# Column maxima of the quantised layers read from operands turned whole by TensorE, and clamps side by side

**Profile.** One profiled execution on the slowest core, in us unless ns is written; L12 is line 12 of the kernel. 1 busy time (PEld: TensorE's weight loads), 2 busy tenths in 40 slices (PEclk: granted clock), 3 DMA queues, 4 the chain that ended last, 5 costly groups with the idle time before them and its releaser, 6 DMA issues.

```text
span 2147.8 us, 27439 instructions
## 1 busy us (share of the span) xinstructions
PE 1999.5 (93%) x9745; PEld 1646.1 (77%) x9752; DVE 1332.1 (62%) x2816; ACT 799.7 (37%) x1740; POOL 669.7 (31%) x548
## 2 busy tenths in 40 slices
PE   7699999999999999935599999999999899999997
PEld 6578888888888888834478787788877688888886
DVE  5567777777777777788654344634355655554556
ACT  4344444444444444425323232222323333333331
POOL 1211112222111111102303332233203476677772
PEclk9899999999999999977699999999999999999999
DMA  4100000000000000030202210131112011111101
GB/s 174 46 26 14 13 14 12 13 12 13 12 13 12 13 12 1 1 117 1 89 0 72 86 59 21 59 79 59 27 63 79 0 40 59 60 59 60 59 20 40
DMA packets 63960, 86.58 MB, mean 40 GB/s; under 512 B 16129, under 2 KB 28289, under 8 KB 63873
## 3 DMA queue, kind: packets, MB, share of 16 engines
q1 hardware_dynamic: 50560, 82.27, 11.2%
q10 hardware_dynamic: 13312, 3.15, 0.9%
HBM read 78.07 MB, written 4.19 MB: 38 GB/s over the span
## 4 chain that ended last, share of the span: by engine, by line
PE 42%; DVE 6%; POOL 1%; ACT 1%; issue 1%; ACTq 0%; DMA 0%; SPq 0%; POOLq 0%; DVEq 0%
PE ring_bank L91 12%; PE ring_bank L93 12%; PE ring_bank L92 12%; PE side_bank L93 2%; PE side_bank L92 2%; PE side_bank L91 2%; DVE ring_bank L2041 1%; DVE late_amax L1865 1%; PE side_bank L1527 1%; DVE h_lo L2043 0%; ACT h_hi L1781 0%; DVE res L2061 0%; DVE sum_x L2082 0%; PE side_bank L1477 0%; DVE norm_out_stats L2065 0%
## 5 line engine op out<-in xcount | busy, mean ns | idle before, releaser
L867 POOL TENSOR_TENSOR qrot_swapped<-qrot_swapped,sin 128x512 f32<-128x512 f32 x32 | 41.5, 1297 | 588.8 <-DVE qrot_swapped L757 588.8
L2061 DVE SCALAR_TENSOR_TENSOR res<-ring_bank,weight,res 128x512 f32<-128x512 f32 x128 | 92.1, 748 | 202.7 <-PE ring_bank L93 202.6
L91 PE MATMUL ring_bank<-hi_down,h_hi 128*128 128x512 f32 x512 | 201.4, 393 | 6.5 <-DVE h_lo L2043 6.5
L93 PE MATMUL ring_bank<-hi_down,h_lo 128*128 128x512 f32 x512 | 200.4, 391 | 0.0
L686 ACT ACTIVATE probs<-score_bank,neg_max 128x512 f32<-128x512 f32 (+3 forms) x256 | 132.7, 526 | 175.7 <-DVE neg_max L774 175.7
L2184 POOL TENSOR_TENSOR lo_gate<-raw_gate,hi_gate 128x512 fp32r<-128x512 f32 x36 | 46.9, 1303 | 403.3 <-ACT hi_gate L1694 401.2
L91 PE MATMUL ring_bank<-xt_hi,hi_gate 128*128 128x512 f32 x372 | 150.9, 406 | 0.0
L2041 DVE TENSOR_TENSOR ring_bank<-ring_bank,silu 128x512 f32<-128x512 f32 x72 | 50.1, 696 | 156.8 <-ACT silu L1779 156.7
L92 PE MATMUL ring_bank<-xt_lo,hi_gate 128*128 128x512 f32 x372 | 146.9, 395 | 0.0
L93 PE MATMUL ring_bank<-xt_hi,lo_gate 128*128 128x512 f32 x372 | 146.6, 394 | 0.0
L1779 ACT ACTIVATE silu<-ring_bank 128x512 f32<-128x512 f32 x72 | 43.1, 598 | 251.7 <-PE ring_bank L93 228.6
(11 more groups left out here) (428 smaller groups left out, 5753.1 us busy)
## 6 DMA issues: line engine op xcount, KB each, us to landing
raw_gate<-in_w_g SPq DMA_DIRECT2D x16, 1024.0 KB, 5.3
raw_up<-in_w_u SPq DMA_DIRECT2D x16, 1024.0 KB, 7.5
raw_down<-in_w_d SPq DMA_DIRECT2D x16, 1024.0 KB, 5.2
res<-in_x SPq DMA_DIRECT2D x4, 1024.0 KB, 8.2
raw_o<-in_w_o_t SPq DMA_DIRECT2D x8, 512.0 KB, 3.8
out_y<-res SPq DMA_DIRECT2D x8, 512.0 KB, 3.3
x_t<-in_x_t SPq DMA_DIRECT2D x3, 1024.0 KB, 5.8
raw_q<-in_wq_nope SPq DMA_DIRECT2D x8, 384.0 KB, 3.2
```

The lines of the kernel that those rows point to most:

```text
L91: nc.tensor.matmul(out, w_hi, x_hi, start=start, stop=False)
L93: return nc.tensor.matmul(out, w_lo, x_hi, start=False, stop=stop)
L867: nc.gpsimd.tensor_tensor(rot_swapped[:], rot_swapped[:], g.sin[:], ALU.mult).then_inc(rope_swapped, 1)
L2061: nc.vector.scalar_tensor_tensor(row, down[t][:], weight[:, u * QB + t, e:e + 1], row, ALU.mult, ALU.add).then_inc(down_added, 1)
```

**Timings so far.**

| what | value |
|---|---|
| time, median of 3 | 2143.81 us (2143.75 to 2147.21) |
| the profiled execution: own time, span of its profile | 2149.71 us, 2147.8 us |
| mean granted TensorE clock of the core | 0.967 |
| busy share of the span: PE, DVE, ACT, POOL | 93%, 62%, 37%, 31% |
| last matmul of attention starts, first transpose of the expert stage starts | 929.02 us, 1040.17 us |
| granted clock 900 to 929, 938 to 948, 972 to 977, 1000 to 1015 us | 1.00, 0.50, 1.00, 0.50 |

**Computes.**

```python
def _smooth_quant_linear(x, w):            # x: [T, D], w: [O, D]
    amax_x = jnp.max(jnp.abs(x), axis=0)   # column maxima
    amax_w = jnp.max(jnp.abs(w), axis=0)
    s = jnp.sqrt(jnp.maximum(amax_x, EPS) / jnp.maximum(amax_w, EPS))
    s = jnp.maximum(s, EPS)
    xs = x / s
    ws = w * s
    x_scale = jnp.maximum(jnp.max(jnp.abs(xs), axis=-1, keepdims=True), EPS) / QMAX
    w_scale = jnp.maximum(jnp.max(jnp.abs(ws), axis=-1, keepdims=True), EPS) / QMAX
    x_q = jnp.clip(jnp.round(xs / x_scale), -QMAX, QMAX)
    w_q = jnp.clip(jnp.round(ws / w_scale), -QMAX, QMAX)
    return x_q @ w_q.T * x_scale * w_scale.T

def _expert_forward(xe, guw, dw):          # guw: [512, 512], dw: [512, 256]
    h = _smooth_quant_linear(xe, guw)
    gate, up = jnp.split(h, 2, axis=-1)
    a = jax.nn.silu(gate) * up
    return _smooth_quant_linear(a, dw)

x = _layernorm(x + attention(x))
x = _layernorm(x + _L0_xattn_ref(x, fside_BxS2xS2_0, ctx_1024))   # one expert per batch
x = _layernorm(x + experts(x))
```

**Modification.** The tensor `amax` and its strided reductions go. In the first layer TensorE transposes all 16 blocks of an operand (4 row tiles by 4 column blocks of 128x128) into four banks, one per column block, in the order w of batch 0, x of batch 0, w of batch 1, x of batch 1 (`TOPS`), with two sets of four banks in turn; VectorE takes the absolute maximum of each bank. The down weights (`w2`) are turned by TensorE behind those, and their maxima read after the factors of the first layer are made, ahead of the scaling of x. In the second layer both gated operands are multiplied first, turned, and their maxima read. ScalarE now applies the first layer norm to all sixteen row tiles, instead of VectorE to four and ScalarE to twelve. The clamps follow one another. In the second layer the turned rounded w go to banks k + 2 (`turn_bank`), without the wait for ScalarE's read of x.

```diff
--- before.py
+++ after.py
@@ -938,7 +938,6 @@
         w2 = m.sb("w2_rows", [P, U, KD, INNER])
         hidden = m.sb("hidden", [P, U, QB, D])
         gated = m.sb("gated", [P, U, QB, INNER])
-        amax = m.sb("amax", [P, U, 2, D])
         w_row = m.sb("w_s_row", [P, U, D])
         quant_t = m.sb("quantised_t", [P, U, 2, KD, D], BF16)
         top = m.sb("top", [P, U, 2, KD])
@@ -958,7 +957,8 @@
         def sems(name):
             return [m.sem(f"{name}{u}") for u in both]
 
-        w1_in, w2_in, amax_ready, top_mm = sems("w1_in"), sems("w2_in"), sems("amax_ready"), sems("top_mm")
+        w1_in, w2_in, gated_ready = sems("w1_in"), sems("w2_in"), sems("gated_ready")
+        top_mm, top_read = m.sem("top_mm"), m.sem("top_read")
         spread_mm, row_copied, w_scaled = sems("spread_mm"), sems("row_copied"), sems("w_scaled")
         per_ready, x_rounded, w_rounded, clamped = sems("per_ready"), sems("x_rounded"), sems("w_rounded"), sems("clamped")
         qturn_mm, turn_read = sems("qturn_mm"), (sems("x_turn_read"), sems("w_turn_read"))
@@ -981,6 +981,12 @@
         def reads_before(c, i):
             return TURNS // 2 * c + KD * i
 
+        TOPS = ((0, 1), (0, 0), (1, 1), (1, 0))
+
+        def turn_bank(u, i, side, k):
+
+            return bank[u][k + (KD // 2 if i and side else 0)]
+
         @block.sync
         def _(sp):
             def load(c, w, sem, name, u):
@@ -1002,10 +1008,11 @@
                     row = g.res[:, t, :]
                     last = nc.scalar.activation(row, row, ACT.Identity, bias=shift[:, t:t + 1],
                                                 scale=norm[2][:, t:t + 1])
-                    if (t + 1) % QB == 0:
+                    if t == tiles[-1]:
                         last.then_inc(normed_act, 1)
 
-            normalise(1, range(QB, NT))
+            for b in range(B):
+                normalise(1, range(b * QB, b * QB + QB))
             for i, w, n in LINEARS:
                 width = n * P
 
@@ -1022,7 +1029,7 @@
 
                     for k in range(n):
                         act.wait_ge(qturn_mm[u], turns_before(c, i, side) + k + 1)
-                        nc.scalar.activation(quant_t[:, u, side, k, :], bank[u][k][:], ACT.Identity,
+                        nc.scalar.activation(quant_t[:, u, side, k, :], turn_bank(u, i, side, k)[:], ACT.Identity,
                                              bias=round_bias[:, 1:2]).then_inc(turn_read[side][u], 1)
 
                 for u in both:
@@ -1057,7 +1064,6 @@
                                                ALU.mult).then_inc(factors_ready, 1)
                 return norm_apply(nc, norm, lambda t: g.res[:, t, :], range(n_first))
 
-            start.link(normalise(QB, NT))
             chain = start
 
             def tile(t, n=1):
@@ -1066,34 +1072,32 @@
             def source(u, i):
                 return gated[:, u] if i else tile(u * QB, QB)
 
-            def largest(w, u, width):
-
-                dve.wait_ge((w2_in if w is w2 else w1_in)[u], 16 * (c + 1))
-                nc.vector.tensor_reduce(amax[:, u, 1, 0:width], w[:, u].rearrange("p t k -> p k t"), AX_X,
-                                        ALU.max, apply_absolute_value=True).then_inc(amax_ready[u], 1)
-
-            for u in both:
-                largest(w1, u, D)
+            def top_of(u, side, k, data, count):
+
+                dve.wait_ge(top_mm, count)
+                return nc.vector.tensor_reduce(top[:, u, side, k:k + 1], data, AX_X, ALU.max, apply_absolute_value=True)
+
+            norm_factors(nc, start, norm, NT)
+            nc.vector.scalar_tensor_tensor(shift[:], norm[1][:, :, 0], -1.0, norm[2][:], ALU.mult,
+                                           ALU.mult).then_inc(factors_ready, 1)
             for i, w, n in LINEARS:
                 width = n * P
 
-                for u in both:
-                    if i == 1:
+                if i == 0:
+                    for at, (u, side) in enumerate(TOPS):
+                        for k in range(KD):
+                            last = top_of(u, side, k, bank[at % 2][k][:], KD * at + k + 1).then_inc(top_read, 1)
+                    dve.wait_ge(top_read, KD * len(TOPS))
+                else:
+                    for u in both:
                         dve.wait_ge(silu_done[u], c + 1)
-                        chain.link(nc.vector.tensor_tensor(gated[:, u], gated[:, u], hidden[:, u, :, INNER:],
-                                                           ALU.mult))
-                    elif u == 0:
-                        dve.wait_ge(normed_act, 2 * c + 1)
-                        nc.vector.memset(norm[5][:, 0:1], 0.0)
-                    nc.vector.tensor_reduce(amax[:, u, 0, 0:width], source(u, i).rearrange("p t k -> p k t"), AX_X,
-                                            ALU.max, apply_absolute_value=True).then_inc(amax_ready[u], 1)
-                for u in both:
-                    dve.wait_ge(top_mm[u], 2 * (2 * c + i) + 2)
-                    for side in range(2):
-                        last = nc.vector.tensor_reduce(
-                            top[:, u, side, 0:n], bank[u][side][:, 0:width].rearrange("p (k q) -> p k q", k=n),
-                            AX_X, ALU.max)
-                chain.link(last)
+                        nc.vector.tensor_tensor(gated[:, u], gated[:, u], hidden[:, u, :, INNER:],
+                                                ALU.mult).then_inc(gated_ready[u], 1)
+                    nc.vector.memset(norm[5][:, 0:1], 0.0)
+                    for u in both:
+                        for k in range(n):
+                            last = top_of(u, 0, k, bank[u][k][:], KD * len(TOPS) + n * (U + u) + k + 1)
+                    chain.link(last)
                 tops, small = top[:, :, :, 0:n], tiny[:, :, 0:n]
                 ratios, roots = ratio[:, :, 0:n], root[:, :, 0:n]
                 chain.link(nc.vector.tensor_scalar(tops, tops, Q_EPS, None, ALU.max))
@@ -1104,6 +1108,10 @@
                 chain.link(nc.vector.tensor_tensor(small, ratios, roots, ALU.mult))
                 chain.link(nc.vector.tensor_scalar(factor[:, :, 1, 0:n], small, Q_EPS, None, ALU.max))
                 nc.vector.reciprocal(factor[:, :, 0, 0:n], factor[:, :, 1, 0:n]).then_inc(factor_ready, 1)
+                if i == 0:
+                    for u in both:
+                        for k in range(INNER // P):
+                            top_of(u, 1, k, bank[u][k][:], KD * len(TOPS) + INNER // P * u + k + 1).then_inc(top_read, 1)
 
                 def steps(u, side):
 
@@ -1122,6 +1130,10 @@
                 for u in both:
                     dve.wait_ge(spread_mm[u], 2 * (2 * c + i) + 1)
                     row = bank[u][2][:, 0:width]
+                    if i:
+                        dve.wait_ge(gated_ready[u], 1)
+                    else:
+                        dve.wait_ge(normed_act, u + 1)
                     chain.link(nc.vector.tensor_tensor(hidden[:, u, :, 0:width], source(u, i),
                                                        row.unsqueeze(1).to_broadcast([P, QB, width]), ALU.mult))
                     steps(u, 0)
@@ -1133,10 +1145,8 @@
                         row = w[:, u, t, 0:width]
                         last = nc.vector.tensor_scalar(row, row, per[:, u, 1, t:t + 1], ROUND, ALU.mult, ALU.add)
                     last.then_inc(w_rounded[u], 1)
-                for u in both:
-                    clamp(u, 0)
-                    if i == 0:
-                        largest(w2, u, INNER)
+                clamp(0, 0)
+                clamp(1, 0)
                 clamp(0, 1)
                 clamp(1, 1)
                 for u in both:
@@ -1187,14 +1197,35 @@
 
             for i, w, n in LINEARS:
                 width = n * P
-                for u in both:
-
-                    pe.wait_ge(amax_ready[u], 2 * (2 * c + i) + 2)
-                    for side in range(2):
+                if i == 0:
+                    for at, (u, side) in enumerate(TOPS):
+                        if side:
+                            pe.wait_ge(w1_in[u], 16)
+                        else:
+                            pe.wait_ge(normed_act, u + 1)
                         for k in range(n):
-                            last = nc.tensor.transpose(bank[u][side][:, k * P:(k + 1) * P],
-                                                       amax[:, u, side, k * P:(k + 1) * P], g.ident[:])
-                        last.then_inc(top_mm[u], 1)
+                            if at >= 2:
+                                pe.wait_ge(top_read, KD * (at - 2) + k + 1)
+                            for t in range(QB):
+                                rows = w[:, u, t, k * P:(k + 1) * P] if side else g.res[:, u * QB + t, k * P:(k + 1) * P]
+                                last = nc.tensor.transpose(bank[at % 2][k][:, t * P:(t + 1) * P], rows, g.ident[:])
+                            last.then_inc(top_mm, 1)
+                    for u in both:
```

(21 more changed lines are left out.)

**After the run.** Run time stayed within half a per cent, down by 0.38%.

| | before | changed |
|---|---|---|
| time, median of 6 runs each | 2146.07 us (2143.75 to 2148.23) | 2136.47 us (2135.06 to 2139.28) |
| ratio, 95% interval | | 0.9962 (0.9950 to 0.9974): faster by 0.26% to 0.50% |
| profiled execution: own time, span | 2149.71, 2147.8 us | 2138.84, 2136.9 us |
| mean granted TensorE clock | 0.967 | 0.970 |

Beside the first median of before (2143.81) the new one is 7.3 us less, beside that of the six runs 9.6 us; the ratio stands for about 8.1 us.

What follows compares the result with a forecast made beforehand. The prediction took VectorE's strided maxima to bound the non-overlapped quantised stage up to the first scaling. Its terms, 4.2 + 2.8 + 0.4 + 2.7 + 0.3 = 10.4 us off, gave 2133.4 us, range 2129.5 to 2138.5.

Steps and rivals of the forecast that it cites:

- the bound: Quantised stage, about 931 to 1040 us: overlaps nothing, its time goes straight into the end; VectorE bounds it to the first scaling.
- First maxima: First layer, before scaling x: TensorE transposes and bank reads finish the maxima 5.6 us earlier, at 949.2; 4.2 us remain.
- the reads of the down weights ahead of the scaling: First layer: four reads, 2.6 us, stand before the scaling, where VectorE waited only 1.21 us.
- TensorE's start: Start of the quantised stage: TensorE begins its transposes at 937 us, slowly, at 0.246 us each.
- The forecast's end of the first four reads: First layer: four groups of four slow transposes give the first maxima by 941.4 us.
- Clamps: First layer, before the product: without two reductions between the clamps, the 2.87 us wait for the last clamp goes; 2.8 us saved.
- faster evictions: First layer's product: VectorE's evictions, fed faster by TensorE, save 0.4 us.
- Second layer: Gated operands' maxima: 6.9 us become a multiply, four reads and about 0.4 of waiting; 2.7 us saved.
- doubled banks of the last transposes: Second layer's last transposes: doubled banks save only 0.3 us, because TensorE paces them at the slow clock.
- The step that failed: Expert stage, behind the quantised stage: the 10.4 us sum has no term for any change in its length.
- a later rise of the clock in the expert stage: Expert stage, within the no-gain case: a clock that rises later costs 4 us more.
- the case against it: Whole kernel: TensorE stays slow, waits eat the second layer's gain, clock rises later; 2145 us. Within 0.2% 0.09, slower 0.02.

**Why the prediction was right in its range and wrong in its sum.**

**The main cause.** The kernel became 8.1 us faster (ratio 0.9962, interval 0.9950 to 0.9974) because VectorE lost its strided column maxima on a path that nothing overlaps: the quantised stage, from the first load of its weights to the first transpose of the expert stage, fell from 109.04 to 95.30 us, 13.7 us less. With the maxima of the first layer, of the down weights and of the gated operands strided again, one at a time, the stage grew by 6.8, 4.5 and 2.8 us, 14.1 in sum. Part of the gain came back in the expert stage, whose instructions are the same: it took 1107.6 us before and 1112.1 after, and 1109.8 in a second profile of the changed kernel. Most of it went where the granted TensorE clock fell to 1.2 GHz for longer or at other instructions than before; where it falls changed with the place at which the stage starts and, less, from one run to the next, so this was bad luck and no work of the change.

**Where the bound was right.** The forecast said that VectorE's reductions bound the quantised stage and that every microsecond there goes to the end of the stage. The runs bear it out. With 72 useless transposes in TensorE's idle time of the old kernel, its later transposes took 1.09 us for eight instead of 1.97, and the stage lost only 0.7 us. With the first layer's strided maxima put back into the new kernel, the stage grew by 6.8 us.

**First maxima: right mechanism, undersized.** The forecast had the maxima of the first layer done 5.6 us earlier, of which the reads of the down weights ahead of the scaling take 1.4 back, 4.2 us in all; it was 5.54 us up to the scaling. TensorE's start was put 5.9 us behind the issue of the first load and came after 5.7. The reads that follow the first four took 0.605 us each and not 0.65, and the last was done 17.1 us behind the issue instead of 18.1: 6.6 us less than before, not 5.6. From there to the scaling it took 5.77 us, 1.06 more than before, where 1.4 was forecast for the reads of the down weights; they took 2.43 us and not 2.6. (The forecast's end of the first four reads, 941.4, is 0.2 us early by its own rates: sixteen transposes at 0.246 us from 937 on and a read of 0.65 end at 941.6.) A strided reduction of 2048 elements took 3.64 us and one of contiguous rows 2.29. The Trainium skill (SBUF — State Buffer, "Door 1: The DMA port swizzle") says that accesses that keep crossing into a new 16-byte line of the memory are penalised; the trace agrees in direction, 3.64 against 2.29 us for as many elements, though the two reductions also differ in what they write, 512 results a partition against 4, and no run parted the two. The same 2048 elements read from PSUM, turned, took four times 0.605, 2.42 us, so the strided form's price was the part that could be saved.

**Clamps: undersized by the eviction.** Two reductions stood between the clamps and are gone from there. The forecast gave 2.8 us for the wait of the product on the last clamp and 0.4 for faster evictions (VectorE's reads of the product); the stretch up to the first eviction became 2.30 us shorter and the eight evictions 2.03. The wait of 2.87 us on the clamp did more than delay the product: the granted clock was lower behind it. In the first 5 us of the product it was 0.66 before and 1.00 after. With the down weights' maxima put back between the clamps TensorE waited 2.64 us again, the clock was 0.66 again and the evictions took 8.28 us against 6.37; in the kernel before with TensorE's idle time filled, where this wait stayed, it was 0.66 and 8.28 too. So the gain of 2.03 us in the evictions belongs to the wait that went.

**Second layer: undersized.** For the gated operands' maxima, turned instead of strided, 2.7 us were forecast and 3.30 measured up to the scaling. I left 0.4 us for waits that weren't there, since VectorE had the second multiply to do while TensorE turned the first operand. With only these maxima strided again this stretch took 2.5 us more (11.59 against 9.05). The doubled banks of the last transposes were priced at 0.3 us; the stretch that holds them, from the scaling to the first eviction of the second layer, fell by 0.57; whether the banks or the clock gave that was not tried.

**The step that failed.** The sum took the expert stage as a constant. It lasted 1103.8 to 1112.1 us in eight profiles of the same instructions. In some kernels the granted clock rose to 2.4 GHz 12 us behind the first transpose, in others 19 to 20 us, and later falls to 1.2 GHz lay and lasted differently. Before and changed kernel are both of the second sort (19.9 and 19.3 us), so the 4.5 us of the first profile were lost further on, where the clock was lower: in the 10 us from 42 us on it was 0.66 against 0.83 before (1.4 us lost around it), from 290 us on 0.83 against 1.00 (2.3 us between 267 and 316 us) and from 332 us on 0.66 against 0.83 (1.3 us). In the second profile of the changed kernel the clock was 1.00 and 0.83 in the last two, as before, and 2.2 us were lost in all. The clock isn't the whole account: 0.7 of the 2.3 us were lost by 280 us at full clock in both kernels, and in the second profile 1.1 us between 510 and 530 us, also at full clock, where TensorE waited 0.92 us for a DMA. And a fall can be free: the one from 589 us on in the first profile, missing in the second, moved nothing.

That the start of the stage matters was tried. Adding 0.8 us of useless VectorE work at the end of the quantised stage made the changed kernel 5.1 us faster (2130.88 against 2135.99 us), and the clock then rose after 11.8 us instead of 19.2; by 41 us into the stage the delayed kernel was 3.5 us ahead. The Trainium skill (TensorE: Matmul & The Clock Gate, Part 1, "What's actually happening") says that the unit which watches TensorE's activity runs freely and doesn't start anew with a kernel, so that the moment of the change depends on where the first matmuls meet it; the traces agree, 11.8 to 19.9 us behind the same instruction. That it meets a given kernel in much the same place in most runs is suggested by the times (all eleven timed runs of the changed kernel took 2135.06 us or more, while the 13.7 us alone would give 2132) and by the two profiles (19.3 and 19.2 us), though the later falls differed between the two; why it does, the runs don't say.

**What hid the errors.** The stage's terms were 3.3 us short (10.4 against 13.7) and the give-back in the expert stage, 4.5 us in one profile and 2.2 in the other, was missing. They nearly cancel: forecast 2133.4, measured 2136.47, inside the range of 2129.5 to 2138.5. The sum came out near for two wrong reasons of opposite sign. The forecast did name a later rise of the clock in the expert stage, at 4 us, but only as part of the case against it; the rise did not come later (19.3 against 19.9 us), the later falls were longer. The range held by luck as much as by the sum.

**Parts that look worthless and aren't.** With the down weights' maxima put back the changed kernel took 2134.51 us, and with the gated maxima strided 2135.04 us, both no slower than the changed kernel's 2136.47. Their stages were 4.5 and 2.8 us longer. The total times say nothing against those parts of the change: the expert stage behind, at another place against the clock, was 6.0 and 4.0 us shorter (1106.1 and 1108.1 against 1112.1 us in the profiles).

**What to carry to other kernels.**

- A column maximum over rows can be taken from operands that an idle TensorE turns whole, block by block into PSUM banks that VectorE reads in turn: here it replaced 3.64 us of strided reduction by 2.42 us and dropped the second pass over the result. Here VectorE bounded the stage and TensorE waited anyway.
- When a change moves the start of a long TensorE stage, compare that stage too, by equal distances from its own start, with the granted clock beside it. Here its length moved by up to 8 us with no instruction changed, as much as the change itself brought.
- Judge the parts of a change by the stretch in which they act. To see whether a total is only the clock's luck, add a small delay ahead of the long stage and time that.

**What was not expected of the hardware.**

- Four VectorE instructions of 0.8 us together, that nobody needs, ahead of a long TensorE stage made a kernel of 2136 us faster by 5.1 us.
- Behind a wait of 2.6 to 2.9 us of TensorE the granted clock was 0.66 in the first 5 us of a product in three kernels of three, and 32 matmuls took 8.77 us in the two whose traces hold them all; in the five profiles without the wait they took 7.07.
